# A shared expert's second product in plain 32-bit form, and drains replaced by waits on single instructions

**Trace summary.** The page is one execution under the profiler, slowest core; times in us unless marked ns, Lnnn a source line. Parts: engine busy times, 40 slices in busy tenths (PEclk is TensorE's granted clock), DMA queues, the critical chain, the costliest instruction groups (busy, mean ns, idle before and its releaser), DMA issues.

```text
span 912.9 us, 26908 instructions
## 1 busy us (share of the span) xinstructions
PE 824.5 (90%) x8382; PEld 759.6 (83%) x8382; DVE 649.5 (71%) x2199; ACT 518.1 (57%) x1357; POOL 545.1 (60%) x654
## 2 busy tenths in 40 slices
PE   4677888999999977999999999986989999999897
PEld 3577878999999965888888888875889998999896
DVE  4886646777777465778788888773566777777487
ACT  5654422666666436776867767673423666666322
POOL 4476554676677516777899988873331676766200
PEclk9899989999999988999999999998999999999999
DMA  7864124445444543344536324236114464554682
GB/s 200 243 223 142 69 78 129 113 130 134 126 138 125 103 71 47 46 84 72 103 77 139 101 54 106 95 83 226 42 59 131 124 184 145 150 171 122 213 301 70
DMA packets 75383, 113.50 MB, mean 124 GB/s; under 512 B 9425, under 2 KB 59441, under 8 KB 74097
## 3 DMA queue, kind: packets, MB, share of 16 engines
q1 hardware_dynamic: 49488, 63.52, 24.2%
q0 software_dynamic: 25760, 48.26, 20.9%
HBM read 59.49 MB, written 52.26 MB: 122 GB/s over the span
## 4 chain that ended last, share of the span: by engine, by line
PE 33%; POOL 11%; issue 10%; DMA 4%; DVE 3%; ACT 1%; SPq 1%; DVEq 1%; another core or an unknown queue 1%; POOLq 0%; ACTq 0%
POOL expert_out L964 8%; PE PSA L1584 8%; PE PSA L1605 4%; PE PSA L1629 4%; PE PSA L1660 3%; POOL YIDX L959 3%; PE PSA L1470 3%; DMA X<-expert_out 2%; PE PSA L1637 2%; PE PSA L1432 2%; PE PSA L1642 2%; PE PSA L1592 1%; DVE X L1325 1%; DVEq L1162 1%; PE PSA L1651 1%
## 5 line engine op out<-in xcount | busy, mean ns | idle before, releaser
L964 POOL DMA_INDIRECT expert_out<-MEM,YIDX x142 | 148.5, 1046 | 99.5 <-ACT MEM L1104 96.8
L939 POOL DMA_INDIRECT expert_rows<-MEM,POSU x128 | 129.4, 1011 | 84.8 <-issue 32.4
L1527 PE MATMUL PSA<-EGUh,MEMR 128*128 x568 | 172.4, 345 | 5.6 <-DVE MEMR L1297 2.9
L1470 PE MATMUL PSA<-MEMR,SGUh 128*128 128x256 f32 x720 | 152.4, 295 | 0.8 <-issue 0.7
L1470 PEld LDWEIGHTS PSA<-MEMR,SGUh 128*128 128x128 f32 x720 | 118.8, 190 | 4.0 <-issue 3.8
L1072 ACT ACTIVATE MEM<-PSA 128x256 f32<-128x256 f32 (+1 forms) x96 | 36.6, 381 | 142.1 <-DVE MEMR L1241 59.1
L1527 PEld LDWEIGHTS PSA<-EGUh,MEMR 128*128 128x128 f32 x568 | 102.8, 188 | 8.6 <-issue 7.9
L1470 PE MATMUL PSA<-MEMR,SGUl 128*128 128x256 f32 x360 | 104.5, 290 | 0.6 <-issue 0.6
L1485 PE MATMUL PSA<-SDh,MEMR 128*128 128x256 f32 (+1 forms) x384 | 87.0, 291 | 11.8 <-DVE MEMR L1241 9.2
L1527 PE MATMUL PSA<-EGUl,MEMR 128*128 x284 | 91.4, 322 | 0.0
L1091 ACT ACTIVATE MEM<-PSA 128x176 f32<-128x176 f32 x142 | 45.1, 317 | 72.8 <-PE PSA L1527 49.8
(11 more groups left out here) (181 smaller groups left out, 2365.9 us busy)
## 6 DMA issues: line engine op xcount, KB each, us to landing
MEM<-expert_rows SPq DMA_DIRECT2D x142, 130.0 KB
X<-expert_out POOLq DMA_DIRECT2D x16, 512.0 KB, 5.9
rows_turned<-EGUl SPq DMA_DIRECT2D x7, 1024.0 KB, 5.5
MEMR<-rows_turned SPq DMA_DIRECT2D x14, 512.0 KB, 5.5
X<-in_L_attn_x SPq DMA_DIRECT2D x8, 512.0 KB, 5.8
X<-in_L_attn_bo POOLq DMA_DIRECT2D x8, 512.0 KB, 9.5
expert_rows<-FILL SPq DMA_DIRECT2D x30, 130.0 KB
expert_out<-MEM,YIDX POOLq DMA_INDIRECT x142
```

The lines of the kernel that those rows point to most:

```text
L939: pool.indirect_dma_start(out=rows_d[n.f], out_offset=bass.IndirectOffsetOnAxis(ap=POSU[:, k, i:i + 1], axis=0), in_=XN[n.xn][:, c, :], in ...
L964: pool.indirect_dma_start(out=y_d[f], out_offset=bass.IndirectOffsetOnAxis(ap=YIDX[:, j % 8:j % 8 + 1], axis=0), in_=YS[j % 3], in_offset= ...
L1470: last = mm(t[0:h, w * HALF:(w + 1) * HALF], SGU[b][:, w, k, j * P:j * P + h], XT[slot][a][:, k, hf * HALF:(hf + 1) * HALF], start=i == 0, ...
L1527: last = mm(t[:, 0:2 * HE], XGR[j % 2][a][:, k, :], EGU[b][:, bass.ds(e, 1), k, :], start=i == 0, stop=i == 3 * KD - 1)
```

**Timings so far.**

- median of three runs: 916.1 us
- profiled execution: 914.41 us
- its span: 912.9 us
- TensorE matmul busy: 824.5 us (90%)
- VectorE busy: 649.5 us (71%)
- ScalarE busy: 518.1 us (57%)
- GpSimd busy: 545.1 us (60%)

**Task.**

```python
x = x + 0.5 * ffn(layernorm(x))
x = x + attn(layernorm(x))
x = x + 0.5 * ffn(layernorm(x))

def ffn(xf):                       # E = 8, K = 2, H = 176, HS = 352
    probs = softmax(xf @ gate_w.T)
    weights, indices = top_k(probs, 2)          # weights then sum to 1
    g, u = xf @ w_gate[e], xf @ w_up[e]         # for each expert e
    out = sum of combine[t, e] * (silu(g) * u) @ w_down[e]
    sgate = sigmoid(xf @ shgate_w)
    return out + sgate * ((silu(xf @ shw_gate) * (xf @ shw_up)) @ shw_down)

def attn(x):                       # 16 heads of 16
    q, k, v = rope(x @ Wq), rope(x @ Wk), x @ Wv
    beta = clip(sigmoid(x @ Wg + bg), 0.8, 0.9995)
    S_t = beta_t * S_(t-1) + phi(k_t) v_t       # phi = elu + 1
    z_t = beta_t * z_(t-1) + phi(k_t)
    return (phi(q_t) S_t / (phi(q_t) z_t + 1e-6)) @ Wo + bo
```

**Change tried.** For the 36 units of the first stage the product of silu and up stays one 32-bit array, and the second product is two plain 32-bit matmuls against an unsplit copy of its weights, SDF, in place of six fp32r ones. SDF lies where a low piece of the attention's projection weights will be; those two weight pieces are loaded and split during the first expert pass. The expert results of groups 0 and 1 are loaded in halves and added on VectorE, where accumulating transfers of GpSimd had added them. Most of VectorE's drains become waits on a counter raised by the instruction needed, the row statistics of a later group are put between the steps of the routing, and the store of the late halves waits for the sum itself. Shifts of the work list are changed.

```diff
--- before.py
+++ after.py
...
-WHEN = dict(scores=-0.12, mask=0.21, select=0.34, turn_copy=-0.15, back=0.88, attend=1.2, proj=-1.99, rope=-1.53, v_copy=-1.51, rope_sum=-1.02,
-            turn=-0.5, values=0.52, ocopy=0.92, wo_turn=1.48, wo_copy=1.61, state=0.34, phi_exp=-1.02, state_sum=0.51, state_scale=1.0,
-            state_wide=1.21, wo=1.86, phi=-0.8, wo_add=2.36, tile_stats=-8.46, tile_stats2=2.51, sum=-11.6, bias=-0.24, stats=-5.43, power=-4.84,
-            scale=-4.66, xt=-4.36, xt_copy=-4.08, xt_low=-3.85, beta=-3.09, beta_tanh=-2.69, beta_decay=-2.63, decay=-2.47, decay_read=-2.06)
-WHEN2 = dict(stats=5.66, power=6.06, scale=6.34, xt=6.56, xt_copy=6.95, xt_low=6.61, gap=0.01, rout=7.09, rout_copy=7.45, rturn=7.37, top=7.88,
-             top_tanh=8.19, rank=8.63, place=8.62, scatter=9.93, every=1.08)
-FEED = dict(split=-1.732, split_every=0.287, stats=-3.076, power=-2.485, scale=-2.37, half=0.01, xt=-2.073, xt_copy=-2.09, xt_low=-2.06, gap=0.281, rout=-1.491,
-            rout_copy=-1.55, rturn=-1.3, top=-1.386, top_tanh=-0.91, rank=-0.71, place=-0.739, scatter=-0.415, every=0.2, unit=-1.254, unit_every=0.276,
+PLAIN_SUMS = (0, 1)
+WHEN = dict(first_sum=-9.09, scores=-0.12, mask=0.21, select=0.34, turn_copy=-0.15, back=0.88, attend=1.2, proj=-1.99, rope=-1.53, v_copy=-1.51, rope_sum=-1.02,
+            turn=-0.5, values=0.52, ocopy=0.92, wo_turn=1.48, wo_copy=1.61, state=0.34, phi_exp=-1.02, state_sum=0.51, state_scale=1.016, state_wide=1.21,
+            wo=1.937, phi=-0.8, wo_add=2.36, tile_stats=-8.46, tile_stats2=2.518, sum=-11.646, bias=-0.24, stats=-5.43, power=-4.84, scale=-4.66, xt=-4.471,
+            xt_copy=-4.08, xt_low=-3.85, beta=-3.09, beta_tanh=-2.69, beta_decay=-2.63, decay=-2.209, decay_read=-2.06)
+WHEN2 = dict(stats=5.66, power=6.06, scale=6.34, xt=6.78, xt_copy=6.95, xt_low=6.61, gap=0.01, rout=7.09, rout_copy=7.45, rturn=7.538, top=7.88, top_tanh=8.19,
+             rank=8.63, place=8.864, scatter=9.93, every=1.08)
+FEED = dict(split=-1.732, split_every=0.287, stats=-3.076, power=-2.485, scale=-2.37, half=0.01, xt=-2.073, xt_copy=-2.09, xt_low=-2.06, gap=0.281, rout=-1.365,
+            rout_copy=-1.55, rturn=-1.3, top=-1.31, top_tanh=-0.91, rank=-0.71, place=-0.739, scatter=-0.415, every=0.2, unit=-1.254, unit_every=0.276,
             table=3.74, ends=-4.472, slots=-1.883, blank=-1.74, fixed=3.74, held=0.886, held_every=0.187)
+OWN = dict(xt_low1=0.023, xt2=-0.087, rank2=0.211, place2=0.064, place4=-0.267)
...
+UNITS = dict(fill=-11.28, fill_every=1.007, after=32.92, after_every=0.26)
...
+PLAIN = 6 * (NG - len(RAMP))
+LATE_PIECES = ((6, 12), (10, 18))
...
+AHEAD = 2
...
+    def hidden(self):
+        if self.pending and self.pending[-1][4] >= PLAIN:
+            self.add("hidden", self.pending[-1][4], self.pending[-1][3])
...
+            for k, (load, split) in enumerate(LATE_PIECES):
+                if f == 0 and j == load:
+                    self.add("load", NP - KD + k)
+                if f == 0 and j == split:
+                    self.add("split", NP - KD + k)
...
-        self.sums(0, (0, 1))
-        for g in range(2, NG):
+        for g in PLAIN_SUMS:
+            self.add("first_load", g)
+            for h in range(2):
+                put("first_sum", 4 * g + h, g, h)
+        for g in range(len(PLAIN_SUMS), NG):
...
-        WP = [sb(f"WP{k}", [P, KD, QKV], F32R) for k in "hl"]
+        WP = [sb("WPh", [P, KD, QKV], F32R)]
+        with nc.sbuf_tensor("SDF", [P, 3, D], F32) as SDF:
+            pass
+        WP.append(sb("WPl", [P, KD, QKV], F32R))
...
+        PRODUCT = [MEM[:, ZH + k * HALF:ZH + (k + 1) * HALF] for k in range(3)]
...
+        FIRST = [MEM[:, a:a + RW2].rearrange("p (t k d) -> p t k d", t=GT, k=2) for a in (0, ZH - 2 * GT * RW)]
...
+                if k == NP - KD:
+                    for g in (4, 5):
+                        ready(sp, ("gu", 0, g, 1, 2))
...
+                    sp.dma_start(SDF[:, 0:2, :], sd_d[0:2 * P, :].rearrange("(t p) d -> p t d", p=P)).then_inc(s_sdf, 16)
+                    sp.dma_start(SDF[0:HJ[2], 2, :], sd_d[2 * P:HS, :]).then_inc(s_sdf, 16)
...
+            def first_load(g):
+                if g == 0:
+                    for y in range(3):
+                        sp.wait_ge(s_ys[y], y_stores(0, y))
+                for h in range(2):
+                    sp.dma_start(FIRST[g][:, 2 * h:2 * h + 2], y_view[0][:, g * GT + 2 * h:g * GT + 2 * h + 2, :, :]).then_inc(s_first[g][h], 16)
...
-                sp.wait_ge(s_out, out_turn[g, hf] + 1)
+                taken(sp, ("py", 1, g, hf))
...
-                if m >= 2:
+                if m >= PLAIN + 2:
                     low_done(act, m - 2)
+                elif m >= 2:
+                    taken(act, units[m - 2])
                 a(TH[m % 2][0:h, :], t[0:h, 0:HALF], ACT.Silu).then_inc(s_th, 1)
...
+            def step(op):
+                op.then_inc(s_step, 1)
+                steps[0] += 1
+                return steps[0]
...
+            def row_figures(g, c):
+                if c == 0:
+                    dve.wait_ge(s_x[g], 16)
...
+                return step(v.bn_stats(ST[g % AHEAD][:, c, :], X[:, g * GT + c, :]))
...
             def stats(r):
                 n = norms[r]
-                settle()
+                figures = STA
                 if n.kind == "F" and n.f == 0:
-                    dve.wait_ge(s_x[n.g], 16)
-                    for c in range(GT):
-                        v.bn_stats(ST[:, c, :], X[:, n.g * GT + c, :])
+                    figures = ST[n.g % AHEAD]
+                    if n.g < AHEAD:
+                        figured[n.g] = [row_figures(n.g, c) for c in range(GT)][-1]
+                    dve.wait_ge(s_step, figured[n.g])
+                else:
+                    if n.kind == "F":
+                        figures = ST[0]
                     settle()
                 for c in range(GT):
-                    v.bn_aggr(MV[:, c, :], (STA if n.kind == "A" else ST)[:, c, :])
-                settle()
+                    last = v.bn_aggr(MV[:, c, :], figures[:, c, :])
+                dve.wait_ge(s_step, step(last))
                 if r > 0:
                     dve.wait_ge(s_rstd, r)
                 v.tensor_scalar(VE[:, :], MV[:, :, 1], LN_EPS, None, ALU.add)
                 v.tensor_scalar(NM[:, :], MV[:, :, 0], -1.0, None, ALU.mult).then_inc(s_var, 1)
...
+            def between(later, c):
+                if later is not None:
+                    figured[later] = row_figures(later, c)
+
+            def top(r, later):
                 n = norms[r]
                 q = n.f * NG + n.g
                 t = ready(dve, ("rturn", r))[:, 0:P].rearrange("p (c e) -> p c e", c=GT)
@@ -1207,23 +1264,27 @@
                 if q > 0:
                     dve.wait_ge(s_wt, q)
                 v.tensor_copy(LG[:, :, :], t[:, :, 0:E + 1]).then_inc(free(("rturn", r)), 1)
-                settle()
+                between(later, 0)
+                taken(dve, ("rturn", r))
                 for c in range(GT):
-                    v.max(TOP[:, c, :], LG[:, c, 0:E])
-                settle()
+                    last = v.max(TOP[:, c, :], LG[:, c, 0:E])
+                maxima = step(last)
+                between(later, 1)
+                dve.wait_ge(s_step, maxima)
                 v.tensor_tensor(GAP[:, :], TOP[:, :, 1], TOP[:, :, 0], ALU.subtract)
                 for c in range(GT):
                     last = v.max_index(IDX[:, c, :], TOP[:, c, :], LG[:, c, 0:E])
                 last.then_inc(s_gap, 1)
-                settle()
-                v.tensor_tensor(HOT, bc(bc(iota[:, 0:E], 1, GT), 1, 2), bc(IDX[:, :, 0:2].rearrange("p c k -> p k c"), 3, E), ALU.is_equal)
+                between(later, 2)
+                dve.wait_ge(s_gap, q + 1)
+                hot = v.tensor_tensor(HOT, bc(bc(iota[:, 0:E], 1, GT), 1, 2), bc(IDX[:, :, 0:2].rearrange("p c k -> p k c"), 3, E), ALU.is_equal)
                 if n.g == 0:
-                    v.memset(RUN[:, 0, :], 0.0)
-                settle()
-                v.tensor_tensor(MX, HOT[:, 0], HOT[:, 1], ALU.add)
-                settle()
-                v.tensor_tensor_scan(CS, CN[:, C_SEG:C_SEG + E * GT], MXE, 0.0, ALU.mult, ALU.add)
-                settle()
+                    hot = v.memset(RUN[:, 0, :], 0.0)
+                hot = step(hot)
+                between(later, 3)
+                dve.wait_ge(s_step, hot)
+                dve.wait_ge(s_step, step(v.tensor_tensor(MX, HOT[:, 0], HOT[:, 1], ALU.add)))
+                dve.wait_ge(s_step, step(v.tensor_tensor_scan(CS, CN[:, C_SEG:C_SEG + E * GT], MXE, 0.0, ALU.mult, ALU.add)))
                 run = RUN[:, n.g * GT + 1:(n.g + 1) * GT + 1, :].rearrange("p t e -> p e t")
                 v.tensor_tensor(run, CS.rearrange("p (e t) -> p e t", t=GT), bc(RUN[:, n.g * GT, :], 2, GT), ALU.add).then_inc(s_hot, 1)
...
+                if 3 <= m < PLAIN:
+                    dve.wait_ge(s_dn, m - 2)
```

(176 more changed lines are left out.)

**Estimate beforehand.** The prediction saw no full engine in the first stage, TensorE waiting behind others, and serial transfers and drains on later chains. It took 916.1 - 5 - 5 - 3, with 1 us more for earlier scatters: about 902 us, between 886 and 914.

**After the run.** Run time went down by 1.5%.

The changed kernel takes 899.8 us (median of 10 runs, 896.73 to 901.47) against 913.0 us for the kernel before (10 runs, 908.19 to 920.43): a ratio of 0.985, interval 0.982 to 0.9879. The forecast was 902 us, worked out from a before of 916.1 us (median of three runs): as a difference, 14.1 us were forecast and 13.2 measured. The profiled execution of the changed kernel took 903.36 us, with a span of 901.6 us.

A forecast was written before the change was run, and what follows sets the result against it.

The forecast's parts named there:

- the tail's: Tail: single drains of up to 1.31 us stand on the chain; waits on the needed instruction give 3 us.
- the entry to attention: Entry to attention: two serial transfers (5.96, 5.66 us) become one parallel load and VectorE sums; 6 us at most, 5 likely.
- the drains outside the tail: First stage: drains mentioned beside the copy and subtraction removed from each unit, with no time of their own.
- the lighter units shorten the first stage by 4 to 6 us: First stage: 36 units lose a ScalarE copy and a VectorE subtraction, about 15 us per engine; stage 4 to 6 us shorter.
- The waits of TensorE that the forecast went by: First stage: TensorE's largest wait, 20.2 us in six waits for VectorE's low halves; gain counted well under waits removed.
- The price of the plain product: First-stage units on TensorE: plain products 1.06 us against 0.71 us split, 0.35 us more each, 12.6 us for 36.
- The strongest case for a slower kernel: First stage: TensorE sets it, 12.6 us paid in full, kernel near 920 us; slower by over 1% given 0.09.
- relief for the first stage only: First stage: two weight pieces moved to the expert stage, listed among work removed, with no separate time.

**Why the prediction was right, and for partly wrong reasons.**

**The main cause of the gain is the exchange of VectorE's drains for waits on single instructions.** A drain holds VectorE's queue until everything it has in hand is finished; a wait names the one instruction that is needed. On the kernel before, that exchange alone (with the row statistics moved between the steps of the routing) brought 912.5 to 901.8 us, a ratio of 0.9888, where the whole change gives 0.985. The whole change without it took 909.8 us, 0.9983, which can't be told from no change. Put back one at a time into the changed kernel, the tail's drains cost 7.4 us and the routing's 8.4 us. Put back together, with the row statistics at their old place, they cost 10.0 us: the two do not add up.

**The total was right, in good part by luck:** 902 us forecast, 899.8 us measured, faster by over 1% as the likeliest case. Of its terms only the tail's came about as it was reasoned. Ten of the 14 us were forecast for the first stage and the entry to attention, by steps that did not give them, and the drains outside the tail, which it named in passing and gave no time, made up for it (8.4 us when those of the routing were put back).

**The step that failed: the lighter units shorten the first stage by 4 to 6 us.** The stage did get 6.4 us shorter, but not by the plain product. With the split form back and all else as changed, the stage was as short (146.8 us) and the kernel took 897.2 us against 899.8. Two kernels that differ up to there only in the shifts of the work list ended the stage at 156.1 and 146.8 us, so the shifts did it: they bring the last group's routing, whose filler stores and fetches the first expert slot waits for, forward. Under these shifts the work taken from ScalarE and VectorE in the units lay beside that path; the plain product under the old shifts was not run. The waits of TensorE that the forecast went by, 20.2 us behind the low pieces of the turned rows, don't measure what lighter units give: they fell to 14.9 us with the drains' exchange alone, to 12.1 us in the change, and to 8.7 us in the change with the split form back.

**The price of the plain product was mis-sized.** The forecast took 0.35 us a unit from a row of the output projection that took 1.06 us; that row was one of the longer ones, and 18 of 29 such rows on the same trace's chain took 0.86 or 0.87 us. Among the units the plain product measured 0.86 against 0.71 us, so 0.15 us, or 5.4 us for 36 units in place of 12.6. The strongest case for a slower kernel, that TensorE alone would set the first stage, did not come: TensorE still waited 12.1 us for the turned rows there.

**What the plain product costs elsewhere was left out.** The unsplit weights share memory with the projection's low piece, so two weight pieces and the small loads behind them are issued during the first expert pass. From its first to its last slot the pass grew from 141.5 to 145.1 us, and it took 140.9 us with the split form back. The forecast counted this move as relief for the first stage only.

**The entry to attention gave 1.2 us, not 5** (34.0 to 32.8 us), though the step that the forecast reasoned from came true. The two serial transfers left the chain, and the norm of the first rows came 16.3 us after the last expert product in place of 22.8. But shared-expert work that had run ahead of the norm now runs between the norm and the first projection: TensorE computed for 6.1 of the 11.2 us there before and for 11.3 of 16.5 us after, and over the whole stretch for 28.6 of 34.0 and 27.1 of 32.8 us. What the transfers held up was not what filled the stretch; TensorE stood idle for only 5.4 us of it to begin with.

**The tail was right in its mechanism:** 3 us forecast, 4.9 us in the two traces. Three tails with drains took 61.2 to 62.2 us, five without them 56.0 to 57.3 us. VectorE does the same sums and splits; behind each drain the next operation starts 0.17 us later against the end of the one ahead, some 5.6 us over the 33 drains that count, and TensorE's waits for low pieces there fall from 6.1 to 2.0 us.

**The drains of the routing** are worth as much as the tail's by the times. Where in the span those 8.4 us lie is not shown: the one profiled execution with them was its kernel's fastest, and no stretch of it stands out from those of kernels without them.

The new shifts are no plain gain either. The first stage is 6 to 10 us shorter than before in the six kernels that have them, but attention took 298.4 and 298.7 us with the old ones, and 301.6 to 304.1 us in these six, with either form of the product (they also have the VectorE sums at the entry). With the drains exchanged and the split form in both, the new shifts and those sums took 897.2 us where the old ones took 901.8, and the intervals of the two ratios overlap; so their net worth is not settled.

**What to carry to other kernels.**

Before counting work that leaves a stage, find what ends the stage, and ask whether the work lies on that path: a long wait of one engine behind another does not say that lighter work on the second will end the stage sooner. Where a wait is taken out, ask what else fills the stretch, and count no more than the busiest engine's idle time in it. A drain on an engine that others wait for is paid by those others: count its drains and look for their rows on the chain, in every stage that has them, before weighing larger changes. When a change frees memory by moving loads, price the issue of each load where it lands. Take a price from many rows of a trace, not from one.

**What the runs showed of the hardware.**

A VectorE drain lasts until the operations ahead of it have ended: one that started at 880.37 us, behind a sum of 1.23 us and two shorter operations, lasted until the last of them ended at 882.07 us. The next operation started 0.09 us (median of 33) after the end of the one ahead. Without a drain it started 0.08 us before that end: in the changed tail a multiplication started at 871.94 us while the sum begun at 870.80 us, 1.22 us long, had not ended. A sum that waits for the counter of the sum ahead started 0.04 us after its end. The Trainium skill, in "VectorE: DVE Perf Modes", section "The DRAIN you can't avoid", says that a semaphore after each of eight copies cost nothing over one after the last; no run here shows that case, and the page gives no price for an explicit drain.

Two plain 32-bit products of 128 x 128 by 256 columns take four records and 0.86 us in a row of units; six fp32r products take 0.71 us. One plain product thus costs 0.43 us against 0.12 us, 3.6 times. The Trainium skill, in "FP8 and Floating Point Precision", section "TensorE Precision Notes", puts a true 32-bit product at four passes through the array, near what this trace shows.

The weight loads and small loads that were moved took 0.36 to 0.47 us each of SyncE to issue, and 0.33 to 0.49 us of ScalarE.
